# One 192-column operation for three linear parts of the Runge-Kutta stages

### What is the reference?

```python
def _derivative(q, p, drive, coupling, bias):
    i_couple = jnp.tanh(q) @ coupling.T
    dq = q - q ** 3 / 3.0 - p + drive + i_couple + bias
    dp = EPSILON * (q + ALPHA - BETA * p)
    return (dq, dp)

def _rk4_step(q, p, drive, coupling, bias):
    dq1, dp1 = _derivative(q, p, drive, coupling, bias)
    dq2, dp2 = _derivative(q + 0.5 * DT * dq1, p + 0.5 * DT * dp1, drive, coupling, bias)
    dq3, dp3 = _derivative(q + 0.5 * DT * dq2, p + 0.5 * DT * dp2, drive, coupling, bias)
    dq4, dp4 = _derivative(q + DT * dq3, p + DT * dp3, drive, coupling, bias)
    q_next = q + DT / 6.0 * (dq1 + 2 * dq2 + 2 * dq3 + dq4)
    p_next = p + DT / 6.0 * (dp1 + 2 * dp2 + 2 * dp3 + dp4)
    ...
# q, p: 32 x 256; 32 steps, each with its own drive
```

### What does the change do?

The sum under the linear parts is kept divided by the factor of the step's first q. With that, adding this q to the linear parts of stages 2, 3 and 4 (numbered 1, 2 and 3 in the code) takes the same factor, 1, in each, and one `tensor_tensor` of 3 x 64 columns, whose q operand is read three times by a broadcast, replaces three operations of 64 columns. The factor is put back in `base`, which now multiplies `linear` by it. The factor that `base` held for `cub` goes into `sq`. The new operation stands in the slot `second` of stage 1; before, one of the three stood ahead of this stage's `sq`, one in `second` and one in `third`. ScalarE's scale factors for `pscaled` are other constants.

```diff
@@ -57,6 +57,11 @@
         rows.append([a + STAGE_H[s] * b for a, b in zip(rows[0], slope(s))])
     rows.append([(-a + b + 2.0 * c + d) / 3.0 + STAGE_H[3] * e for a, b, c, d, e in zip(*rows, slope(3))])
     return rows
+
+
+def first_factors(rows):
+
+    return [1.0, 1.0 - STAGE_H[1] * rows[1][1], 1.0 - STAGE_H[2] * rows[2][1], -1.0 / 3.0 - STAGE_H[3] * rows[3][1], 1.0]
 
 
 VEC = {}
@@ -688,6 +693,8 @@
 
             ROWS = recovery_rows()
             PSCALE = [-h * row[0] for h, row in zip(STAGE_H, ROWS)] + [ROWS[4][0]]
+            FIRST = first_factors(ROWS)
+            PSCALE = [scale / first for scale, first in zip(PSCALE, FIRST)]
 
             def scale_p(j):
 
@@ -1517,19 +1525,19 @@
 
             def stage(t, s, own_q, q, linear, ready, second=None, third=None, late=False):
 
-                squared = mark(V.tensor_tensor(kb(sq[:]), q, q, ALU.mult))
+                squared = mark(stt(kb(sq[:]), q, -STAGE_H[s] / 3.0, q, ALU.mult, ALU.mult))
                 if second:
                     second()
                 if late:
                     low(t, s)
                 dve.wait_ge(dve_step, squared)
-                cubed = mark(stt(kb(cub[:]), kb(sq[:]), -3.0 - 3.0 * own_q / STAGE_H[s], q, ALU.add, ALU.mult))
+                cubed = mark(stt(kb(cub[:]), kb(sq[:]), STAGE_H[s] + own_q, q, ALU.add, ALU.mult))
                 if not late:
                     low(t, s)
                 ready()
                 group_work(t // UNROLL, 4 * (t % UNROLL) + s, 0)
                 dve.wait_ge(dve_step, cubed)
-                based = mark(stt(base[:], cub[:], -STAGE_H[s] / 3.0, linear, ALU.mult, ALU.add))
+                based = mark(stt(base[:], linear, FIRST[s], cub[:], ALU.mult, ALU.add))
                 if third:
                     third()
                 group_work(t // UNROLL, 4 * (t % UNROLL) + s, 1)
@@ -1614,14 +1622,17 @@
                 scaled = lambda j: dve.wait_ge(p_scaled, 5 * t + j + 1)
                 lined, added = [None] * 3, [None]
 
-                def line(n, q, row, j=None):
-
-                    src = kb(pscaled[:, j] if j is not None else lin[:, n])
-                    if j is not None:
-                        scaled(j)
-                    else:
-                        dve.wait_ge(dve_step, lined[n])
-                    lined[n] = mark(stt(kb(lin[:, n]), q, row, src, ALU.mult, ALU.add))
+                def first_lines(q):
+
+                    scaled(3)
+                    lined[:] = [mark(V.tensor_tensor(
+                        lin[:].rearrange("p j (k b) -> p j k b", k=KB), q.unsqueeze(1).broadcast_to([P, 3, KB, B]),
+                        pscaled[:, 1:4].rearrange("p j (k b) -> p j k b", k=KB), ALU.add))] * 3
+
+                def line(n, q, row):
+
+                    dve.wait_ge(dve_step, lined[n])
+                    lined[n] = mark(stt(kb(lin[:, n]), q, row / FIRST[n + 1], kb(lin[:, n]), ALU.mult, ALU.add))
 
                 def add_p(q, row):
 
@@ -1644,11 +1655,9 @@
                 stage(t, 0, 1.0, q0, pscaled[:, 0], lambda: scaled(0),
                       second=None if t else lambda: drive_lows(KB * NH - 1), late=True)
 
-                line(0, q0, 1.0 - H1 * ROWS[1][1], 1)
                 dve.wait_ge(q_ready, 4 * t + 2)
                 stage(t, 1, 0.0, q1, lin[:, 0], lambda: dve.wait_ge(dve_step, lined[0]),
-                      second=lambda: line(1, q0, 1.0 - H2 * ROWS[2][1], 2),
-                      third=lambda: line(2, q0, -1.0 / 3.0 - H6 * ROWS[3][1], 3))
+                      second=lambda: first_lines(q0))
 
                 line(1, q1, -H2 * ROWS[2][2])
                 dve.wait_ge(q_ready, 4 * t + 3)
```

### Where does the old version spend its time?

The page is one execution under the profiler, slowest core; times in us unless marked ns, Lnnn a source line. Parts: engine busy times, 40 slices in busy tenths (PEclk is TensorE's granted clock), DMA queues, the critical chain, the costliest instruction groups (busy, mean ns, idle before and its releaser), DMA issues.

```text
span 522.1 us, 13417 instructions
## 1 busy us (share of the span) xinstructions
PE 448.6 (86%) x4832; PEld 311.2 (60%) x4832; DVE 430.9 (83%) x1690; ACT 318.8 (61%) x880; POOL 48.7 (9%) x77
## 2 busy tenths in 40 slices
PE   2999979998999989997589997488897988888886
PEld 2655665557555665566334442377676876767676
DVE  3969775786777775789989784999999999999994
ACT  1387854786478736795658745364655656555563
POOL 2010420224021211133000000000000000000000
PEclk9999999999999999998889999597879879788899
DMA  8972401200202000000000000000000000000000
GB/s 288 416 302 62 104 21 60 60 21 0 81 20 61 0 0 1 0 1 0 0 1 1 0 1 0 1 3 1 2 1 11 10 1 11 1 11 10 0 11 22
DMA packets 10127, 20.82 MB, mean 40 GB/s; under 512 B 1456, under 2 KB 4720, under 8 KB 9456
## 3 DMA queue, kind: packets, MB, share of 16 engines
q1 hardware_dynamic: 9536, 19.89, 11.2%
q10 hardware_dynamic: 560, 0.60, 0.3%
HBM read 19.40 MB, written 1.08 MB: 39 GB/s over the span
## 4 chain that ended last, share of the span: by engine, by line
DVE 49%; PE 32%; ACT 10%; issue 5%; POOL 2%; DMA 1%; SPq 0%; DVEq 0%; ACTq 0%
PE bank L753 29%; DVE base L1532 5%; DVE lin L1624 5%; DVE qs L1538 4%; PE score L753 3%; DVE cub L1526 3%; DVE sq L1520 3%; DVE big L1278 3%; DVE pacc L1634 2%; POOL ptx L467 2%; ACT sraw L554 2%; ACT ptx L561 2%; DMA ao_sb<-xtok 1%; ACT ao_sb L529 1%; DVE thlo L1516 1%
## 5 line engine op out<-in xcount | busy, mean ns | idle before, releaser
L753 PE MATMUL bank<-x,pairs_store 128*128 128x512 f16 x384 | 85.7, 379 | 0.5 <-DVE x L1138 0.5
L753 PE MATMUL score<-th,coup_part 128*128 128x32 f16 x1024 | 48.1, 182 | 18.6 <-ACT th L716 16.5
L753 PEld LDWEIGHTS bank<-x,pairs_store 128*128 128x128 f16 x384 | 37.2, 98 | 43.3 <-DVE x L1138 1.0
L467 POOL TENSOR_TENSOR ptx<-pt,ptx 32x256 f16<-32x256 f32 x64 | 44.8, 700 | 194.5 <-ACT ptx L561 190.9
L529 ACT ACTIVATE big<-bank,pass_b 128x512 f16<-128x512 f32 x64 | 42.7, 684 | 28.7 <-PE bank L753 26.1
L716 ACT ACTIVATE th<-qs 128x64 f16<-128x64 f32 x96 | 24.5, 255 | 49.6 <-DVE qs L1538 49.6
L753 PE MATMUL bank<-pairs_store,ao_sb 128*128 128x256 f16 x384 | 46.1, 275 | 9.7 <-DVE ao_sb L1278 6.4
L753 PEld LDWEIGHTS score<-th,coup_part 128*128 128x128 f16 x1024 | 36.2, 100 | 30.1 <-ACT th L716 28.2
L1278 DVE SCALAR_TENSOR_TENSOR big<-bank,pass_b,big 128x512 f16<-128x512 f32 x64 | 45.0, 737 | 9.3 <-ACT big L529 9.1
L753 PEld LDWEIGHTS bank<-pairs_store,ao_sb 128*128 128x128 f16 x384 | 36.5, 98 | 16.3 <-DVE ao_sb L1278 7.5
L753 PE MATMUL bank<-pairs_store,x 128*128 128x512 f16 x192 | 43.4, 379 | 0.0
(11 more groups left out here) (196 smaller groups left out, 1009.3 us busy)
## 6 DMA issues: line engine op xcount, KB each, us to landing
wqk_sb<-wqk SPq DMA_DIRECT2D x16, 256.0 KB, 2.9
wv_sb<-wv SPq DMA_DIRECT2D x4, 512.0 KB, 5.9
wo_sb<-wo SPq DMA_DIRECT2D x4, 512.0 KB, 3.8
f_sb<-ffn_w SPq DMA_DIRECT2D x2, 1024.0 KB, 14.0
ao_sb<-xtok SPq DMA_DIRECT2D x4, 256.0 KB, 6.1
big<-ada_w SPq DMA_DIRECT2D x1, 1024.0 KB, 10.4
x_sb<-xT SPq DMA_DIRECT2D x1, 1024.0 KB, 13.4
w_sb<-w1T SPq DMA_DIRECT2D x1, 1024.0 KB, 15.7
```

Of the source, the lines that this page charges most:

```text
L467: nc.gpsimd.tensor_tensor(ptx[s, 1, :, s], pt[s], ptx[s, 0, :, s], ALU.subtract).then_inc(ptx_ready, 1)
L753: return nc.tensor.matmul(dst, lhsT, rhs, start=start, stop=stop, **kw)
```

### What were the times without the change?

| what | value |
|---|---|
| median of 3 runs | 523.45 us (522.48 to 524.35) |
| profiled execution, its own time | 523.84 us |
| span of the profiled execution | 522.1 us |
| VectorE (DVE) busy | 430.9 us, 83% of the span, 1690 instructions |
| TensorE (PE) busy | 448.6 us, 86% |
| ScalarE (ACT) busy | 318.8 us, 61% |
| VectorE in the stretch from 380 to 420 us | 39.49 of 40 us busy |
| chain that ended last, by engine | DVE 49%, PE 32%, ACT 10%, issue 5% |

### What did the forecast say?

The prediction took the round trip from q through tanh, `thlo` and matmuls to the next q as the bound. A later `thlo` adds 3.2 to 3.8 us, less a few tenths given back: 526.4 us, range 523.6 to 528.0.

### Faster or slower?

The kernel now needs 0.64% more time.

| what | before | after |
|---|---|---|
| median | 524.51 us (522.48 to 525.26, 6 runs) | 528.09 us (527.68 to 528.25, 6 runs) |
| ratio | 1 | 1.0064, 95% interval 1.0045 to 1.0083 |
| span of the profiled execution | 522.1 us | 526.4 us |
| instructions on VectorE | 1690 | 1626 (two fewer in each of 32 steps) |
| VectorE busy from 380 to 420 us | 39.49 us of 40 | 38.62 us of 40 |

What follows compares the result with a forecast made beforehand.

Steps and rivals of the forecast that it cites:

- The round trip sets the stage, and not VectorE's occupancy: Recurrence: q-to-q round trip sets stages; if occupancy did, 0.13 us a step off, near 519.3 us; faster by over 0.3%: 0.08.
- delay of `thlo`: Stage 1: the longer operation in `second` starts `thlo` 0.10 to 0.12 us later, 3.2 to 3.8 us over 32 steps.
- The operation ahead of `sq` filled a gap: Stage 1, between q and `sq`: without this operation `sq` can hardly start more than 0.02 us earlier.
- The size of the new operation: The 192-column operation in `second` of stage 1: would record about 0.35 us and occupy about 0.27 us of VectorE.
- What the other parts give back: Stage 1 after `thlo`: steps with a longer feed-forward piece give back a few tenths of a us through the empty `third`.
- The total: Whole kernel: 526.4 us, 523.6 to 528.0; slower by over 0.3% 0.75, within 0.3% 0.17, faster by over 0.3% 0.08.

### Why was the prediction right, and where it was off?

The main cause: the 192-column operation stands between the arrival of the stage's q and `thlo`, where it is on the round trip of a stage, while two of the three operations that it replaces cost that round trip almost nothing. `thlo` starts 0.80 us after the q instead of 0.70 (medians), stage 1 has a median of 1.455 us instead of 1.375, and the kernel takes 528.09 us instead of 524.51. Moving one 64-column operation of the kernel before to that place, and nothing else, cost about as much: a ratio of 1.0065 (2.73 us by the medians), against the change's 1.0064. With the new algebra kept and three 64-column operations at the old places, the ratio was 0.9999.

**The round trip sets the stage, and not VectorE's occupancy: held.** VectorE was busy 39.49 us of 40 in a stretch of the recurrence and looked like the limit. But before the change its order reached `thlo` 0.03 us after the float32 tanh was done, and after `thlo` it had room in most steps while the matmuls ran. In the first two steps of each group of four, removing the operation there gave nothing back: where the clock was the same, stage 1 grew by 0.10 us, the whole delay of `thlo`. The Trainium skill, page Perfetto Trace Analysis, section Optimizing Scalar/DVE Operations, says that larger operations can improve throughput if the engine is saturated, and that otherwise, where VectorE makes other engines wait, breaking instructions up may let work be done sooner. The trace agrees with the second: taking 64 of the 192 columns out into an operation of their own ahead of `sq`, one operation more, brought the ratio to the kernel before down from 1.0064 to 1.0013, with `thlo` at 0.75 us after the q.

**The operation ahead of `sq` filled a gap: held.** It was forecast that `sq` could start at most 0.02 us earlier without it. `sq` started 0.26 us after the q with nothing between them, and 0.28 with a 64-column operation between.

**The size of the new operation: held.** It was estimated to record 0.35 us and to occupy 0.27. It recorded 0.35, and the next operation started 0.27 us after it; 64 columns occupy 0.135. The Trainium skill, page VectorE: DVE Perf Modes, section on the TRN2 errata, gives 58 cycles and one for each column at 0.96 GHz; an estimate from these figures of the Trainium skill is 127 ns for 64 columns and 260 ns for 192. The trace agrees to within 10 ns for the distances between starts, 135 and 270 ns; the recorded durations, 0.22 and 0.35 us, are longer.

**What the other parts give back was undersized.** The forecast took 0.10 to 0.12 us a step, 3.2 to 3.8 us in all, less "a few tenths" for steps with a longer piece of the feed-forward layer. The delay of `thlo` held: 0.10 us by the medians. But stage 1 grew by only 2.39 us in sum, so 0.8 to 1.4 us was given back. By the step's place in its group of four the median of stage 1 grew by 0.12, 0.10, 0.03 and 0.05 us; 0.02 us of the 0.12 is that more of these stages ran at the 1.2 GHz level of TensorE's clock after the change. In the third step the piece behind `thlo` is a 0.36 us operation; VectorE behind `thlo` had made that stage 1.42 us long already, and the removal of the operation behind `base` pays there. In the fourth a ScalarE operation of 0.58 us held the tanh back, so that `thlo` had started 0.74 us after the q before, and only 0.06 of the delay was new. Half of the steps have one of the two; the forecast counted one kind and too little of it.

**The total landed near the forecast all the same, in part by luck: by terms that it didn't hold.** It forecast 526.4 us, 523.6 to 528.0, on a time before of 523.45, that is 2.95 us more. The measured medians differ by 3.58, with the interval of the ratio meaning 2.4 to 4.4 us. The 528.09 us lies 0.09 above the upper end that was forecast, as the time before came out at 524.51 over six runs; the ratio of 1.0064 on 523.45 gives 526.8. Of the difference, 2.39 us is stage 1. In the profiled pair, single long stages (0.92 us in stage 3) and an end that was 2.2 us longer, with TensorE's clock at its 1.2 GHz level, add to it, and a first q that came 0.96 us earlier takes off; none of the three stood in the forecast. They need not come with the change: with one operation moved, the kernel's profile had neither the further long stages nor the slow end, and with the three operations back at their old places it had a slow end of 13.7 us with a ratio of 0.9999. How much of the remaining microsecond of the medians is the clock stays open.

### What carries over to other kernels?

Fusing operations saves an engine's time, but the fused one has one place: look where each of its parts stood, and whether that place was on the path or in a gap where the engine waited anyway. An engine that is busy 99% of a stretch can still have its limit in a round trip; compare the moment when its next critical operation starts with the moment when that operation's input is ready. Where a loop runs through several engines, put the longest independent work behind the operation that the other engines wait for, and only as much as fits there.

### What did the runs show of the hardware?

On VectorE a 64-column operation that needs the result of the one just ahead started 0.25 to 0.26 us after it, and one that doesn't need it about 0.135 us after it. So there was room for one independent 64-column operation between two dependent ones at a cost of 0.02 us (0.27 from `sq` to `cub`, against 0.25 with nothing between), and a second one cost its full 0.135 (0.40).

TensorE's granted clock behind the recurrence was 1.00 for 4 us in the profile of before and 0.50 (1.2 GHz) in that of after. In the 10 us ahead TensorE had been busy 8.08 us in the one and, up to and into the fall, 8.23 us in the other. What follows the last q write took 12.1 us in the one and 14.3 us in the other, with the same operations. Within the recurrence the lower level cost little: a stage 1 of the first step of a group took 1.35 us at 1.00 and 1.37 at 0.50 before the change, and 1.45 and 1.47 after it.
